# Two-layer attention and expert kernel: the next job's first expert pieces ahead of the last job's end, two accumulators, a new order of steps

## The chip, the cores and the metric

One Trainium2 core runs the whole program. The metric is the device time of one execution in microseconds; the profile beside it is one execution, recorded on that core.

## The reference

The input is 16 rows of 128 tokens of width 128, with a context of 77 tokens for each row. Four layers add to it, one after the other:

```
x = x + softmax(norm(x) ctx^T) ctx                        # A
x = x + attention with expert-mixed Wq, Wk, Wv of norm(x) # B: 4 experts, mean-pooled gate, top 2
x = x + rotary cross attention of norm(x) on ctx          # C
y = x + norm(causal attention of norm(x))                 # D
h = relu(y W1[e] + b1[e]); eo = h W2[e] + b2[e]           # 8 experts, FF = 512
out = y + norm(sum_e combine[:, e] * eo[e])               # top 2 of 8 by gate, all 8 computed
```

The last two lines are called the experts here. All eight are computed for every token and weighted by `combine`, which is zero but for two.

## The kernel before

The 16 rows are cut into 8 jobs of two rows (256 tokens). Layers A to D of a job are a chain of 67 steps (`way`); five such chains, lanes 0 to 4, are under way at a time, so lanes 0, 1 and 2 run two jobs and lanes 3 and 4 one. Lane 5 (`MOE`) runs the experts of job 0, 1, ... 7 in turn, and lane 6 splits the weights once. The table `ORDER` has a digit for each step of the program: the lane whose next step stands there. Every engine goes through this one list and issues its share of each step, in order, and waits on semaphores where it must. A second table, `TAKEN`, says which of the eight PSUM banks each step gets.

The experts of a job are 32 hidden units of 128 in 16 pieces. A piece `moe n` is:

- on TensorE the up products of units 2n and 2n+1 into one bank (six matmuls, lines 776 to 778, in half precision with `w1hi`, `w1lo` and the two halves `yhi`, `ylo` of y), and then the down products of units 2n-4 and 2n-3, two pieces behind: an even unit in full precision (line 713), an odd one as three products of halves (lines 722 and 726);
- on ScalarE two relus into the ring `hT` (line 929);
- in the step `halve n`, the high half of the odd unit on VectorE (line 1161, a cast) and the low half on GpSimd (line 1286; in job 7 on VectorE, line 1164).

After four units VectorE adds the expert's product, weighted, into `acc` (`take_up`, line 1063). A job begins with `moe_start`: a matmul of the weighted bias (line 767, which needs `combT`, made by the step `D.cT` with lines 639 and 1057), copied by ScalarE into `acc` (line 922). It ends with `moe_end`: the last four down products, the last two take-ups, mean and variance on VectorE (lines 1070 and 1073) and the scale on GpSimd (lines 1205 to 1212); and with `moe_out` (normalised by ScalarE, line 861; finished by GpSimd, lines 1308 and 1310; in job 7 by VectorE) and `store`. There is one `acc`, so ScalarE waits before line 922 until line 861 has read it:

```
elif kind == "moe_start":
    after(act, s_zF, g)
    act.wait_ge(s_accinit, g + 1)
```

In the lanes, a step `M` is four row maxima on VectorE (line 1139), `D.yT`, `D.lg` and `top` lead from y to the experts' weights, and `ylo` (line 1297) is the last thing a job's first up product needs. GpSimd ranks the gate's values in `D.lg` (lines 1220 to 1227).

Of the kernel before, what the change touches and what calls it, by code (L numbers as in the profile page):

```python
# [16 lines left out]
E0, E1, FF = 4, 8, 512  # L17
# [67 lines left out]
def way(lane):  # L85
# [31 lines left out]
    "0120410021403104201401240213406301342310223666064101066402100206616041210042313100421020214002201300"  # L117
    "2114230113240014102312010622140141202416360014321014043102100304423223106143201013240231310013314103"
    "2311042313013210360434114203200142200133021023420141224013255515513512555035355021510521045502133505"
    "1505555240325531154553205350155215023351042215513402402153205253402555500552055145135015530410425431"  # L120
    "0420155213045505125051143205451555200504542155501152311502354155550315250523451503255254252145335502"
    "4431125553205252512555142555250312205351053250250124055552055025015125552450515052044125554525051124"
    "2505550555521405555250515140551552550051555525551255510220101052501501525051252552555201555255150512"
    "5525555115555152521555551251155525155515255251555555522155555552555522552555255525525555555555255555"
    "255555555555555555555555555555555555555"
# [4 lines left out]
    "0123456701234567012345670123456701234567012340567105234671025734612570461257043612516720453176420531"  # L130
    "7604523176204573462057134620571436201547326015432160543271065423710246571042567301542673504217635042"
    "7135643271657432615734026154702561470256314270562314035621403756124073560124375264031752640167524051"
    "6372406513724501374256401327651403764510347652410376532410653721065342715042371504237503462073542073"
    "1542307152630761502613450621734506217351062715406127546301275460124765071254371025143760514376510437"
    "6015371602751640257164023516401263450312657031625473162547031625470367254067142506715420715432057413"
    "2045127604512760431276340247630527630524763526473152764105127604513276413247650324760524316702453167"
    "4023416702356172035614203571420572140576240657210657321506742165074321653074653021765302761503276153"
    "4763157426153072615310752641037206431520467315204673520463152074615230462153745632170563427056314720"
    "7631420756142370516427035614702536147023564172036547"
# [3 lines left out]
def uses(step):  # L143

    kind = step[0]
    if kind in ("stack", "M", "E"):
        return NQ
    if kind == "moe":
        return 1 + int(step[2] > 0 and step[2] % 2 == 0)
    if step[2:] == ("B.mix",):  # L150
        return SPS
    return int(kind in ("hop", "moe_start", "moe_end") or kind == "PV" and step[3] == 0)


def rounds(lane):

    return 1 if lane == PRE else JOBS if lane == MOE else len(range(lane, JOBS, LANES))


def schedule():  # L160
# [5 lines left out]
    for c in ORDER:  # L166
# [7 lines left out]
        for slot in range(uses(step)):  # L174
# [16 lines left out]
def build(nc, x, ctx, turned, pack, rows, half, w1, w2, b2, out):  # L191
    with ExitStack() as stack:
# [16 lines left out]
        b2f = sb("b2f", [96, SPS * D])  # L209
# [83 lines left out]
        acc = sb("acc", [128, SPS, D])  # L293
# [6 lines left out]
        zF = outb  # L300

# [38 lines left out]
        s_accinit, s_acc = sem("s_accinit"), sem("s_acc")  # L340
# [32 lines left out]
        def vacated(g, step, slot):  # L373
# [11 lines left out]
            if kind == "moe":  # L385
                if slot:
                    return s_acc, (E1 + 1) * g + step[2] // 2 + 1
                return s_relu, 2 * (n + 1)
            if kind == "moe_start":
                return s_acc, (E1 + 1) * g + 1  # L390
            if kind == "moe_end":
                return s_acc, (E1 + 1) * (g + 1)
# [14 lines left out]
        def emptied(e):  # L407

            return (("moe", MOE, 2 * e + 2), 1) if e < E1 - 1 else (("moe_end", MOE), 0)

        def products(j, e):

            return bank(j, *emptied(e))
# [69 lines left out]
        def _(sp):  # L483
# [26 lines left out]
            for dst, src in ((w2f, w2), (b2f, b2)):  # L510
                sp.dma_start(dst[:], src).then_inc(s_moe, 16)

            for g, st in STEPS:
# [13 lines left out]
                elif kind == "store":  # L527
                    sp.wait_ge(s_outb, g + 1)
                    sp.sem_inc(s_passed, 1)
                    sp.dma_start(out[g * SPS:(g + 1) * SPS].rearrange("b t d -> t b d"), outb[:]  # L530
# [4 lines left out]
        def _(pe):  # L535
# [171 lines left out]
            def down(j, k):  # L707
                e, c = divmod(k, CH)
                o = take_bank(pe, j, *emptied(e)) if c == 0 else products(j, e)
                if k % 2 == 0:  # L710
                    pe.wait_ge(s_relu, j * UNITS + k + 2)
                    for i in range(SPS):
                        last = mm(o[:, i * D:(i + 1) * D], hT[:, k % HRING, i * T:(i + 1) * T], w2f[:, k, :],  # L713
# [20 lines left out]
            for g, st in STEPS:  # L734
# [23 lines left out]
                elif kind == "moe_start":  # L758
                    s = g % LANES
                    if g == 0:  # L760
                        pe.wait_ge(s_moe, N_MOE * 16)
                        pe.wait_ge(s_w1lo, SPLITS)
# [640 lines left out]
```

## Time and profile before

| | |
|---|---|
| median of 3 runs | 473.28 us (470.6 to 474.01) |
| the profiled execution's own time | 472.13 us |
| its span, first to last instruction | 470.3 us |
| mean granted TensorE clock | 0.979 |
| TensorE busy | 430.8 us (92% of the span) |

The profiled execution took 1.8 us more than its span. Its time lies between the lowest and the median run. A busy share is the time in which an engine had an instruction under way; that of matmuls overlaps, since the next one starts before the last has ended.

### The profile page before, as it was taken

The page shows a single profiled execution, that of the slowest core. Times are in us where ns is not written, and L with a number is a line of the kernel's source. Part 1 is how long each engine was busy: PE and PEld are TensorE (multiplying, and loading weights), DVE is VectorE, ACT ScalarE, POOL GpSimd, SP SyncE. Part 2 cuts the span into 40 slices and gives each one's busy share as a digit, 9 for nine tenths or more (in the row PEclk, how much of TensorE's full clock was granted, in tenths as well). Part 3 has the DMA queues.
Part 4 walks back from the last instruction along what each step waited for, and adds up shares of the span by engine and source line. Part 5 has one row for each costly group of instructions (what it writes and reads, how often), then busy time and mean ns, then how long its engine had stood idle before and what let it go on. Part 6 is the DMA issues. An engine that isn't in the chain of part 4 may idle for free.

```text
span 470.3 us, 19012 instructions
## 1 busy us (share of the span) xinstructions
PE 430.8 (92%) x7773; PEld 361.9 (77%) x7773; DVE 357.1 (76%) x1074; ACT 337.3 (72%) x831; POOL 263.6 (56%) x527
## 2 busy tenths in 40 slices
PE   7867887988789999999999999999999999999795
PEld 5745565666667889787888888888888989889694
DVE  5589998997888788698968787777847839555565
ACT  2576776988879767986789778777687495675452
POOL 3594453151348776658564557675565856777500
PEclk9797998999999999999999999999999999999998
DMA  6940000000000000000000000000000000000000
GB/s 184 392 163 1 9 3 8 10 3 5 3 3 14 2 15 3 14 3 3 13 3 15 4 3 3 13 3 4 3 14 2 4 13 3 3 13 2 11 1 13
DMA packets 8028, 11.53 MB, mean 25 GB/s; under 512 B 600, under 2 KB 7304, under 8 KB 7560
## 3 DMA queue, kind: packets, MB, share of 16 engines
q1 hardware_dynamic: 7944, 10.32, 6.6%
q8 instruction: 63, 1.03, 0.9%
q14 instruction: 21, 0.17, 0.1%
HBM read 9.27 MB, written 1.05 MB: 22 GB/s over the span
## 4 chain that ended last, share of the span: by engine, by line
PE 61%; DVE 19%; POOL 10%; ACT 5%; issue 3%; SPq 1%; DMA 1%; POOLq 0%; DVEq 0%; ACTq 0%
PE bk L713 9%; PE bk L702 7%; DVE m L1139 6%; PE bk L776 5%; PE bk L722 5%; PE bk L778 4%; PE bk L777 4%; PE bk L688 3%; PE bk L726 3%; ACT w1f L907 2%; PE bk L681 2%; PE bk L658 2%; PE bk L621 2%; PE bk L674 2%; PE bk L606 1%
## 5 line engine op out<-in xcount | busy, mean ns | idle before, releaser
L929 ACT ACTIVATE hT<-bk,pk 128x256 f32<-128x256 f32 x256 | 106.4, 481 | 39.4 <-PE bk L778 39.1
L907 ACT ACTIVATE w1f<-bk 128x512 f32<-128x512 f32 (+1 forms) x192 | 98.5, 602 | 21.8 <-PE bk L688 21.6
L1139 DVE TENSOR_REDUCE m<-bk 128x4 f16<-128x512 f32 (+1 forms) x192 | 105.3, 616 | 5.8 <-PE bk L688 5.2
L1286 POOL TENSOR_TENSOR w2f<-hT,w2f 128x256 f16<-128x256 f32 x112 | 75.6, 681 | 53.0 <-DVE w2f L1161 52.9
L713 PE MATMUL bk<-w2f,hT 128*128 128x128 f32 x512 | 79.2, 277 | 1.6 <-ACT hT L929 1.5
L1161 DVE CAST w2f<-hT 128x256 f16<-128x256 f32 x128 | 46.3, 366 | 34.6 <-ACT hT L929 33.9
L776 PE MATMUL bk<-yhi,w1hi 128*128 128x256 f16 x256 | 70.1, 274 | 0.0
L713 PEld LDWEIGHTS bk<-w2f,hT 128*128 128x128 f32 x512 | 67.2, 191 | 3.7 <-ACT hT L929 1.7
L778 PE MATMUL bk<-yhi,w1lo 128*128 128x256 f16 x256 | 69.8, 273 | 0.0
L777 PE MATMUL bk<-ylo,w1hi 128*128 128x256 f16 x256 | 69.8, 272 | 0.0
L702 PE MATMUL bk<-w1f,val 128*32 128x128 f32 (+1 forms) x1536 | 52.3, 278 | 1.2 <-ACT w1f L907 0.9
L688 PE MATMUL bk<-qk 32*128 32x128 f16 (+2 forms) x1536 | 46.0, 215 | 7.3 <-DVE m L1139 3.6
L702 PEld LDWEIGHTS bk<-w1f,val 128*32 128x32 f32 (+1 forms) x1536 | 40.4, 111 | 9.5 <-issue 3.8
L1063 DVE SCALAR_TENSOR_TENSOR acc<-bk,comb,acc 128x128 f32<-128x128 f32 x128 | 38.3, 340 | 7.6 <-PE bk L726 7.6
L688 PEld LDWEIGHTS bk<-qk 32*128 32x128 f16 (+1 forms) x1536 | 32.9, 98 | 12.8 <-issue 4.9
L722 PE MATMUL bk<-w2hi,w2f 128*128 128x128 f16 x256 | 42.3, 219 | 0.0
L882 ACT ACTIVATE qk<-bk 128x512 f16<-128x512 f32 x72 | 37.8, 606 | 5.3 <-PE bk L658 5.2
L1241 POOL TENSOR_SCALAR ve<-mv 128x2 f32<-128x2 f32 x40 | 9.5, 239 | 56.1 <-DVE mv L1073 55.8
L726 PE MATMUL bk<-w2hi,w2f 128*128 128x128 f16 x256 | 35.3, 219 | 1.0 <-POOL w2f L1286 0.6
L722 PE MATMUL bk<-w2f 128*128 128x128 f16 x192 | 31.7, 219 | 0.0
L1246 POOL TENSOR_TENSOR rstd<-ve,neghalf 128x2 f32<-128x2 f32 x40 | 29.5, 738 | 0.4
L776 PEld LDWEIGHTS bk<-yhi,w1hi 128*128 128x128 f16 x256 | 25.5, 99 | 5.4 <-issue 1.4
(177 smaller groups left out, 972.9 us busy)
## 6 DMA issues: line engine op xcount, KB each, us to landing
w1f<-in_w SPq DMA_DIRECT2D x1, 2048.0 KB, 14.7
w2f<-in_w SPq DMA_DIRECT2D x1, 2048.0 KB, 17.3
pk<-in_pack SPq DMA_DIRECT2D x1, 1690.0 KB, 7.6
xin<-in_x SPq DMA_DIRECT2D x8, 128.0 KB, 2.4
out<-outb SPq DMA_DIRECT2D x8, 128.0 KB, 1.8
ctxT<-in_turned SPq DMA_DIRECT2D x8, 77.0 KB
cin<-in_ctx SPq DMA_DIRECT2D x8, 77.0 KB
hf<-in_half SPq DMA_DIRECT2D x1, 416.0 KB, 10.3
```

The source lines that it names most:

```text
L688: last = mm(o, qs if q_first else ks, ks if q_first else qs, start=q_first and L != "D", stop=L != "D" or t == NT - 1)
L702: last = mm(o[32 * t:32 * t + 32, (2 * i + a) * T:(2 * i + a + 1) * T], val[s][0:nk, m, SHIFT * r:SHIFT * r + 32], probs[0:nk, ring(n, q), ...
L713: last = mm(o[:, i * D:(i + 1) * D], hT[:, k % HRING, i * T:(i + 1) * T], w2f[:, k, :], start=c == 0 and i == 0, stop=False, skip_group_ch ...
L722: mm(o[:, i * D:(i + 1) * D], hi[:, i * T:(i + 1) * T], w, start=False, stop=False, skip_group_check=True)
L726: last = mm(o[:, i * D:(i + 1) * D], lo[:, i * T:(i + 1) * T], w2hi[:, k // 2, :], start=False, stop=c == CH - 1, skip_group_check=True)
L776: mm(o[:, m * W:(m + 1) * W], hi, yhi[s][:], start=True, stop=False)
L777: mm(o[:, m * W:(m + 1) * W], hi, ylo[s][:], start=False, stop=False)
L778: last = mm(o[:, m * W:(m + 1) * W], lo, yhi[s][:], start=False, stop=True)
L907: act.activation(probs[0:nk, ring(n, q), :], bank(g, st, q)[0:nk, :], ACT.Exp, scale=SCALE[L]).then_inc(s_exp, 1)
L929: act.activation(hT[:, k % HRING, :], bank(g, st)[:, m * W:(m + 1) * W], ACT.Relu, bias=P("b1")[:, k:k + 1]).then_inc(s_relu, 1)
L1139: dve.tensor_reduce(m8[s][:, i, NT * q:NT * (q + 1), 0], bank(g, st, q)[:, 0:NT * nk].rearrange("p (t k) -> p t k", t=NT), X_AXIS, ALU.max ...
L1286: pool.tensor_tensor(hlo(u), hT[:, k % HRING, :], hhi(u), ALU.subtract).then_inc(s_hlo, 1)
```

## The change

The way of lane 5 is written anew. A job's last four down products go with the first two up products of the next job: piece 0 of job g+1 carries units 28 and 29 of job g, piece 1 units 30 and 31. The end of job g (`moe_end`) comes behind piece 1 of job g+1, the bias of job g+1 (`moe_start`) behind its piece 2, and the output of job g behind its piece 3. Lane 5 gets a ninth round, which only ends job 7. There are two `acc`, used in turn, so the bias copy of job g waits for the output of job g-2. The ring `hT` runs on over the jobs. The wait for `ylo` stands before piece 0. `b2f` lies in `outb`, which is not used that early, and a semaphore of its own (`s_started`) tells of the bias copy. Both tables are new: 875 digits in place of 839. The instructions are the same in kind and number on every engine (6501 matmuls, 1074 on VectorE, 798 on ScalarE, 523 on GpSimd).

```diff
     if lane == MOE:
-        return ([("moe_start", lane)] + [(kind, lane, n) for n in range(PIECES) for kind in ("moe", "halve")]
-                + [("moe_end", lane), ("moe_out", lane), ("store", lane)])
+        pieces = [[("moe", lane, n), ("halve", lane, n)] for n in range(PIECES)]
+        pieces[1] += [("moe_end", lane)]
+        pieces[2] += [("moe_start", lane)]
+        pieces[3] += [("moe_out", lane), ("store", lane)]
+        return [step for piece in pieces for step in piece]
...
 ORDER = (
-    "0120410021403104201401240213406301342310223666064101066402100206616041210042313100421020214002201300"
+    "0120401013042104103410410643020231244102626606101066001022306662414012010431123040213020214002013200"
...
 def rounds(lane):
-    return 1 if lane == PRE else JOBS if lane == MOE else len(range(lane, JOBS, LANES))
+    return 1 if lane == PRE else JOBS + 1 if lane == MOE else len(range(lane, JOBS, LANES))
...
-        acc = sb("acc", [128, SPS, D])
+        acc = [sb(f"acc{n}", [128, SPS, D]) for n in range(2)]
...
+    b2f = outb[0:96].rearrange("p i d -> p (i d)")
...
                 elif kind == "moe":
                     s, n = g % LANES, st[2]
-                    o = take_bank(pe, g, st)
...
+                    if g < JOBS:
+                        if n == 0:
+                            if g == 0:
+                                pe.wait_ge(s_w1lo, SPLITS)
+                            pe.wait_ge(s_y16[s], 2 * (g // LANES + 1))
+                        o = take_bank(pe, g, st)
...
-                    if n > 1:
+                    if g < JOBS and n > 1:
                         down(g, 2 * n - 4)
                         down(g, 2 * n - 3)
-                elif kind == "moe_end":
-                    for k in range(UNITS - 4, UNITS):
-                        down(g, k)
+                    elif g > 0 and n < 2:
+                        down(g - 1, UNITS - 4 + 2 * n)
+                        down(g - 1, UNITS - 3 + 2 * n)
...
-                elif kind == "moe_out" and g < JOBS - 1:
-                    act.wait_ge(s_rstdF, g + 1)
-                    after(act, s_store, 16 * g)
-                    normalise(zF, acc, rstdF, shiftF).then_inc(s_zF, 1)
-                elif kind == "moe_start":
-                    after(act, s_zF, g)
+                elif kind == "moe_out" and 0 < g < JOBS:
+                    act.wait_ge(s_rstdF, g)
+                    after(act, s_store, 16 * (g - 1))
+                    normalise(zF, acc[(g - 1) % 2], rstdF, shiftF).then_inc(s_zF, 1)
+                elif kind == "moe_start" and g < JOBS:
+                    after(act, s_zF, g - 1)
                     act.wait_ge(s_accinit, g + 1)
...
+                elif kind == "moe" and st[2] % 2 == 0 and (g > 0 if st[2] == 0 else g < JOBS and st[2] > 2):
+                    take_up(*((g - 1, E1 - 2) if st[2] == 0 else (g, st[2] // 2 - 2)))
+                elif kind == "moe_end" and g > 0:
+                    take_up(g - 1, E1 - 1)
```

How the two tables move instructions is seen at three places. The first is TensorE at the passage from job 6 to job 7, where no lane has work left but `D.cT` of lane 2. Before, the last low-half product of job 6 is followed by `D.cT`, the bias and four up products of job 7 with no down product between (the first rows of them):

```order
L726 MATMUL bk<-w2hi,w2f 128x128 x2
L639 MATMUL bk<-hf,halved 96x128
L767 MATMUL bk<-b2s,combT 128x256
L776 MATMUL bk<-yhi,w1hi 128x256
L777 MATMUL bk<-ylo,w1hi 128x256
L778 MATMUL bk<-yhi,w1lo 128x256
```

After the change (lines 781 to 783 are the up products, 717 to 730 the down products, 643 is `D.cT`):

```order
L783 MATMUL bk<-yhi,w1lo 128x256
L717 MATMUL bk<-w2f,hT 128x128 x2
L726 MATMUL bk<-w2hi,w2f 128x128
L726 MATMUL bk<-w2f 128x128
L726 MATMUL bk<-w2hi,w2f 128x128
L726 MATMUL bk<-w2f 128x128
L730 MATMUL bk<-w2hi,w2f 128x128 x2
L643 MATMUL bk<-hf,halved 96x128
L781 MATMUL bk<-yhi,w1hi 128x256
L782 MATMUL bk<-ylo,w1hi 128x256
L783 MATMUL bk<-yhi,w1lo 128x256
```

Up product 0 of job 7 now stands ahead of the last downs of job 6 and of `D.cT`, and the bias is gone from this place to behind piece 2.

The second is ScalarE at the same passage, with what each instruction waits for. Before:

```order
L929 ACTIVATE hT<-bk5,pk 128x256 [waits s_down,s_up]
L929 ACTIVATE hT<-bk5,pk 128x256 [waits s_down]
L861 ACTIVATE outb<-acc,shiftF,rstdF 128x128 [waits s_store,s_rstdF]
L861 ACTIVATE outb<-acc,shiftF,rstdF 128x128
L922 ACTIVATE acc<-bk4 128x256 [waits s_accinit,s_zF]
L929 ACTIVATE hT<-bk7,pk 128x256 [waits s_down,s_up]
L929 ACTIVATE hT<-bk7,pk 128x256 [waits s_down]
```

After:

```order
L937 ACTIVATE hT<-bk2,pk 128x256 [waits s_down,s_up]
L937 ACTIVATE hT<-bk2,pk 128x256 [waits s_down]
L930 ACTIVATE acc1<-bk4 128x256 [waits s_accinit,s_zF]
L937 ACTIVATE hT<-bk5,pk 128x256 [waits s_down,s_up]
L937 ACTIVATE hT<-bk5,pk 128x256 [waits s_down]
L869 ACTIVATE outb<-acc0,shiftF,rstdF 128x128 [waits s_store,s_rstdF]
L869 ACTIVATE outb<-acc0,shiftF,rstdF 128x128
L937 ACTIVATE hT<-bk0,pk 128x256 [waits s_down,s_up]
```

The output of job 6 no longer stands ahead of the first relu of job 7, but behind its fourth piece's.

The third is VectorE where the experts of job 0 begin. Before, from the step ahead of the first cast on:

```order
L1139 TENSOR_REDUCE m<-bk 128x4 x4
L1161 CAST w2f<-hT 128x256
L1042 RECIPROCAL rden<-bk 128x32
L1043 TENSOR_TENSOR xn<-bk,rden 128x256
L1161 CAST w2f<-hT 128x256
L1070 BN_STATS stats<-xn 128x6 x2
L1073 BN_AGGR mv<-stats 128x2 x2
L1139 TENSOR_REDUCE m<-bk 128x4 x4
L1021 TENSOR_TENSOR xnT<-bk,xnT 128x256
L1161 CAST w2f<-hT 128x256 x2
```

After:

```order
L1172 CAST w2f<-hT 128x256
L1150 TENSOR_REDUCE m<-bk 128x4 x4
L1081 BN_STATS stats<-xin 128x6 x2
L1084 BN_AGGR mv<-stats 128x2 x2
L1143 CAST qk<-bk 128x2x256
L1172 CAST w2f<-hT 128x256
L1050 RECIPROCAL rden<-bk 128x32
L1051 TENSOR_TENSOR xn<-bk,rden 128x256
L1150 TENSOR_REDUCE m<-bk 128x4 x4
L1029 TENSOR_TENSOR xnT<-bk,xnT 128x256
L1172 CAST w2f<-hT 128x256
L1150 TENSOR_REDUCE m<-bk 128x4 x4
```

The first cast moved ahead of a group of four row maxima, and such groups stand closer behind it: six between the first and the ninth cast, where two stood.

## Rows read from the trace of the kernel before

**Rows 1.** The page's head and its part 1: busy time of each engine.

```profile
span 470.3 us, 19012 instructions
PE 430.8 (92%) x7773; PEld 361.9 (77%) x7773; DVE 357.1 (76%) x1074; ACT 337.3 (72%) x831; POOL 263.6 (56%) x527
```

**Rows 2.** Busy time by stage: PE, PEld, DVE, ACT, POOL; then granted clock, DMA.

```profile
20.00:150.00 130.00, 108.47 (x2386) 79.35 (x2385) 115.08 (x310) 101.74 (x244) 60.54 (x131) 0.96 0.09 31
150.00:170.00 20.00, 19.38 (x309) 16.97 (x307) 16.35 (x56) 16.40 (x42) 16.33 (x32) 1.00 0.03 9
160.00:410.00 250.00, 246.79 (x4615) 215.43 (x4613) 189.21 (x574) 188.61 (x464) 159.88 (x314) 1.00 0.02 6
200.00:240.00 40.00, 39.84 (x639) 34.42 (x637) 35.96 (x101) 30.00 (x80) 27.54 (x56) 1.00 0.02 6
410.00:430.00 20.00, 19.03 (x218) 17.05 (x219) 9.71 (x32) 14.02 (x35) 15.73 (x29) 1.00 0.03 9
430.00:450.00 20.00, 16.76 (x180) 15.26 (x178) 11.99 (x40) 10.09 (x25) 8.96 (x18) 1.00 0.03 8
450.00:460.00 10.00, 10.00 (x114) 9.52 (x113) 6.54 (x21) 5.81 (x15) 0.00 (x0) 1.00 0.00 0
```

**Rows 3.** Timeline of the passage from job 6 to job 7 (idle before, releaser).

```profile
437.53 0.61 DVE L1063 SCALAR_TENSOR_TENSOR acc<-bk,comb,acc 128x128 f32<-128x128 f32 x2 [1.22 <-PE bk L726]
...
438.70 0.25 DVE L1073 BATCH_NORM_AGGREGATE mvF<-statsF 128x2 f32<-128x6 f32 x2
...
439.04 0.23 POOL L1205 TENSOR_SCALAR shiftF<-mvF 128x2 f32<-128x2 f32 x1 [2.09 <-DVE mvF L1073]
439.11 0.28 PE L767 MATMUL bk<-b2s,combT 96*128 96x256 f16 x1 [1.56 <-DVE combT L1057]
...
440.66 0.88 ACT L861 ACTIVATE outb<-acc,shiftF,rstdF 128x128 f32<-128x128 f32 x2 [4.92 <-POOL shiftF L1207]
...
442.82 0.68 PE L713 MATMUL bk<-w2f,hT 128*128 128x128 f32 x4 [1.47 <-ACT hT L929]
...
443.94 0.28 PE L726 MATMUL bk<-w2hi,w2f 128*128 128x128 f16 x2 [0.21 <-DVE w2f L1164]
```

**Rows 4.** Timeline, two pieces of job 6 in a row on TensorE.

```profile
431.17 0.27 PE L776 MATMUL bk<-yhi,w1hi 128*128 128x256 f16 x1
...
431.28 0.27 PE L777 MATMUL bk<-ylo,w1hi 128*128 128x256 f16 x1
...
432.61 0.27 PE L776 MATMUL bk<-yhi,w1hi 128*128 128x256 f16 x1
```

**Rows 5.** Timeline: `ylo` of job 7, then the next down product.

```profile
434.98 0.67 POOL L1297 TENSOR_TENSOR ylo<-qk,yhi 128x256 f16<-128x256 f32 x1
...
435.48 0.66 PE L713 MATMUL bk<-w2f,hT 128*128 128x128 f32 x4
```

**Rows 6.** Timeline, the bias of job 6.

```profile
410.29 0.28 PE L767 MATMUL bk<-b2s,combT 96*128 96x256 f16 x1 [0.32 <-DVE combT L1057]
```

**Rows 7.** First and last up product (line 776), and the first cast (line 1161).

```profile
L776 PE MATMUL bk<-yhi,w1hi x256: 269/273/283, 148.6 to 461.6; 128*128 128x256 f16 x128
L1161 DVE CAST w2f<-hT x128: 259/294/803, 150.0 to 462.7; 128x256 f16<-128x256 f32 x128
```

**Rows 8.** VectorE by shape: busy us, mean ns, then idle before.

```profile
L1139 DVE TENSOR_REDUCE m<-bk 128x4 f16<-128x512 f32 x128 | 79.3, 687 | 3.7 <-PE bk L688 3.1
L1161 DVE CAST w2f<-hT 128x256 f16<-128x256 f32 x128 | 46.3, 366 | 34.6 <-ACT hT L929 33.9
L1063 DVE SCALAR_TENSOR_TENSOR acc<-bk,comb,acc 128x128 f32<-128x128 f32 x128 | 38.3, 340 | 7.6 <-PE bk L726 7.6
L1139 DVE TENSOR_REDUCE m<-bk 128x4 f16<-128x308 f32 x64 | 25.9, 474 | 2.2 <-PE bk L688 2.1
```

**Rows 9.** Timeline, the ninth piece of job 0 and the last low-half product.

```profile
166.75 0.27 PE L776 MATMUL bk<-yhi,w1hi 128*128 128x256 f16 x1
...
464.30 0.28 PE L726 MATMUL bk<-w2hi,w2f 128*128 128x128 f16 x2
```

More of the change, by code:

```diff
@@ L148, in uses @@
     if kind == "moe":
-        return 1 + int(step[2] > 0 and step[2] % 2 == 0)
+        ends = step[2] % 2 == 0 and (g > 0 if step[2] == 0 else g < JOBS)
+        return int(g < JOBS) + int(ends)
+    if kind == "moe_start":
+        return int(g < JOBS)
     if step[2:] == ("B.mix",):
         return SPS
-    return int(kind in ("hop", "moe_start", "moe_end") or kind == "PV" and step[3] == 0)
+    return int(kind == "hop" or kind == "PV" and step[3] == 0)
 def rounds(lane):
-    return 1 if lane == PRE else JOBS if lane == MOE else len(range(lane, JOBS, LANES))
+    return 1 if lane == PRE else JOBS + 1 if lane == MOE else len(range(lane, JOBS, LANES))
 def schedule():
@@ L173, in schedule @@
         counts[step[0]] = number[g, step] + 1
-        for slot in range(uses(step)):
+        for slot in range(uses(step, g)):
             b = int(next(banks))
@@ L509, in _ @@
             sp.dma_start(w1f[:], w1).then_inc(s_w1in, 16)
-            for dst, src in ((w2f, w2), (b2f, b2)):
-                sp.dma_start(dst[:], src).then_inc(s_moe, 16)
+            for dst, src in ((w2f[:], w2), (b2f, b2)):
+                sp.dma_start(dst, src).then_inc(s_moe, 16)
             for g, st in STEPS:
@@ L526, in _ @@
                     load_rows(g + 1, s)
-                elif kind == "store":
-                    sp.wait_ge(s_outb, g + 1)
+                elif kind == "store" and g > 0:
+                    sp.wait_ge(s_outb, g)
                     sp.sem_inc(s_passed, 1)
-                    sp.dma_start(out[g * SPS:(g + 1) * SPS].rearrange("b t d -> t b d"), outb[:]
+                    sp.dma_start(out[(g - 1) * SPS:g * SPS].rearrange("b t d -> t b d"), outb[:]
                                  ).then_inc(s_store, 16)
@@ L708, in down @@
                 e, c = divmod(k, CH)
-                o = take_bank(pe, j, *emptied(e)) if c == 0 else products(j, e)
+                o = take_bank(pe, *emptied(j, e)) if c == 0 else products(j, e)
                 if k % 2 == 0:
@@ L1060, in take_up @@
                 dve.wait_ge(s_down, j * UNITS + (e + 1) * CH)
-                dve.wait_ge(s_acc, j * (E1 + 1) + e + 1)
+                if e == 0:
+                    dve.wait_ge(s_started, j + 1)
+                else:
+                    dve.wait_ge(s_acc, j * E1 + e)
                 for i in range(SPS):
-                    last = dve.scalar_tensor_tensor(out=acc[:, i, :], in0=products(j, e)[:, i * D:(i + 1) * D],
-                                                    scalar=comb[j % LANES][:, i, e:e + 1], in1=acc[:, i, :],
+                    last = dve.scalar_tensor_tensor(out=acc[j % 2][:, i, :], in0=products(j, e)[:, i * D:(i + 1) * D],
+                                                    scalar=comb[j % LANES][:, i, e:e + 1], in1=acc[j % 2][:, i, :],
                                                     op0=ALU.mult, op1=ALU.add)
@@ L1156, in _ @@
                     dve.tensor_tensor(lo_of_w2(n), odd_of_w2(n), hi_of_w2(n), ALU.subtract).then_inc(s_w1lo, 1)
-                elif kind == "halve":
+                elif kind == "halve" and g < JOBS:
                     k = 2 * st[2] + 1
@@ L1303, in _ @@
                         scales(mvF, veF, rstdF, shiftF).then_inc(s_rstdF, 1)
-                elif kind == "moe_out" and g < JOBS - 1:
-                    s = g % LANES
-                    pool.wait_ge(s_zF, g + 1)
-                    after(pool, s_store, 16 * g)
+                elif kind == "moe_out" and 0 < g < JOBS:
+                    job = g - 1
+                    s = job % LANES
+                    pool.wait_ge(s_zF, job + 1)
+                    after(pool, s_store, 16 * job)
                     link(pool.tensor_tensor(outb[:], zF[:], rows_of("g2"), ALU.mult))
-                    pool.wait_ge(s_base[s], g // LANES + 1)
+                    pool.wait_ge(s_base[s], job // LANES + 1)
                     pool.tensor_tensor(outb[:], outb[:], base[s][:], ALU.add).then_inc(s_outb, 1)
```

128 lines of the change are left out of this document (60 added, 68 removed).

## Prediction

> **What bounds the kernel now.** I read the head of the page first, then busy time by stage, and then the timeline where TensorE pauses. TensorE is busy 430.8 of 470.3 us [rows 1], so all that a new order of the same instructions can win is part of 39.5 us of idle time, and the table by stage says where that lies [rows 2]. From 20 to 150 us, before the experts run, TensorE idles 130 - 108.47 = 21.5 us while VectorE works 115.08 of 130, a share of 0.885: VectorE is the engine to wait for there. The first up product starts at 148.6 [rows 7], and from then on TensorE hardly rests: 3.2 us idle in the 250 us from 160 to 410, none from 450 to 460. Two stretches stand out late: 0.97 us idle from 410 to 430 and 3.24 from 430 to 450. The last 6.0 us, from the last low-half product at 464.30 [rows 9] to the end of the span, are the last take-up, the mean and variance, the output and the store of job 7, which nothing is left to hide; the change leaves them as they are.
>
> The sum is made against the profiled execution, 472.1 us, of which 1.8 lie outside the span. The median of the runs is 1.2 us higher, a quarter of a per cent; about 1% (4.7 us) is what a measurement of this kernel can tell from no change.
>
> **The passage from job 6 to job 7.** The whole of the 3.24 us is here, in three waits [rows 3]. First 1.56 us until the bias matmul: it needs `combT`, which VectorE copies only behind the last take-ups and the mean and variance of job 6. Then TensorE runs four up products without a down product, because none is ready, and stops for 1.47 us on the first relu: ScalarE stood 4.92 us before line 861, which waits for GpSimd's scale of job 6 (439.04 to 440.66, 1.6 us), and the relus are queued behind it. Then 0.21 us for the first low half. A record of a matmul lasts 0.27 us where the next starts after 0.11 [rows 4], so each pause hides another 0.16: 3.24 + 3 x 0.16 = 3.7 us. The change takes all three causes away. The bias comes behind piece 2, `D.cT` ahead of piece 1, line 861 behind piece 3, and the last downs of job 6 have up products between them. What is late next is `ylo`: up product 0 of job 7 now comes where the first of the last four downs began, at 435.48, and `ylo` was done at 434.98 + 0.67 = 435.65 [rows 5]. `top` stands behind the same piece as before, so 0.2 to 0.3 us are given back; `D.lg` is now three pieces ahead of `top` and not five (three pieces are 3 x 1.44 = 4.3 us [rows 4]), and if the ranking needs longer a further piece, 1.4 us, could go. I take 3.7 - 0.3 = **3.4 us gained**, with 2.0 as the low end.
>
> On ScalarE the bias copy waits for the bias matmul with the relus of piece 3 queued behind it. TensorE issues that matmul right behind piece 2, whose downs last longer than its relus, and up product 3 comes after it anyway: nothing lost, at most the 0.4 us of the copy. The wait for the output of job g-2 is met a whole job earlier.
>
> **The other passages.** From job 5 to 6 the same waits show in small: 0.32 us before the bias matmul [rows 6], in a stretch with 0.97 us idle. Work of lanes 1 and 2 covers the rest. `D.cT` of job 6 now stands two pieces ahead. I take **0.8 us gained**, bounds 0 and 1.2 (the 0.97 and what two records hide). The five passages before it lie in the 250 us with 3.2 us idle in all, so I put them at nothing; the cover is lane work, which is still there.
>
> There is a cost to weigh here. GpSimd's scale of job g, 1.6 us, was behind all low halves of job g and ahead of the first of job g+1. It is now behind low half 1 and ahead of low halves 2 and 3 of job g+1. VectorE's take-up, mean and variance took 1.4 us (437.53 to 438.95) and the scale 1.6 [rows 3]. Behind up product 1 come its downs, 1.44 - 0.65 = 0.8 us, then these two, some 0.3 of waits between engines, and low half 2, of `ylo`'s shape and so 0.7 us [rows 5]: 4.8 us. TensorE asks for it in the downs of piece 4, which are 5.2 us behind the same point by 1.44 a piece. The slack is 0.4 us, an estimate from these durations; lane work on TensorE adds to it, lane work on VectorE and GpSimd takes from it. I take 0, and up to the whole 1.6 us a passage as the bound.
>
> **The start and the first expert job.** Ahead of the first up product the new order has 238 lane steps in place of 244. The six that moved behind it cost VectorE 3.3 us by the means of its rows, half of it a group of four row maxima of layer C (25.9 / 16 = 1.6 us [rows 8]), the rest a cast of `stack`, a mean and variance and a subtraction. At VectorE's share of 0.885 that is 3.7 us: first up product at 148.6 - 3.7 = 144.9.
>
> This is not all gain, since the work comes back behind it, and more. Up to the ninth cast the old order has three groups of row maxima, all of layer C (one of them ahead of the first cast), the new one four of layer C and two of layer D at 79.3 / 32 = 2.5 us: 11.4 against 4.9 us. Counting every row of VectorE with its mean, the new order has done 6.0 us more VectorE work by the ninth piece. TensorE's work is the same there within 0.5 us. From the first cast to the seventh, which the downs of piece 8 need, I count 20.0 us on VectorE (five groups of row maxima 9.0; six casts of 46.3 / 128 = 0.36, 2.2; two take-ups of 38.3 / 64 = 0.6, 1.2 [rows 8]; the rest, of means and variances, casts and sums, 7.6).
>
> The first cast then comes at 150.0 - 3.7 = 146.3 [rows 7]. If VectorE never pauses, the seventh comes at 166.3; at the share of 0.90 that it held from 200 to 240 while TensorE was busy 39.84 of 40 us [rows 2], at 168.5. The old kernel's ninth piece asked for its downs at 166.75 + 0.65 = 167.4 [rows 9]. So the stretch ends between 1.1 us earlier and 1.1 us later, and **I take 0**. The far bounds: if VectorE is never waited for, TensorE's own work gives -1.3 us; if VectorE stays at 0.885 and TensorE cannot run ahead of it, 6.0 / 0.885 = +6.8 us.
>
> The remaining 21.5 us of idle TensorE before 150 us depend on some hundred swaps of neighbouring steps. The trace of before does not show how they fall; I put them at 0 and 4 us to either side, a fifth of that idle time.
>
> **Sum.** 472.1 - 3.4 - 0.8 + 0 + 0 = **467.9 us**.
>
> **The rivals.**
> (a) The wait comes back on GpSimd. For it: the slack of 0.4 us, and GpSimd busy 15.73 of 20 us from 410 to 430 [rows 2]. Against it: in most passages lane work on TensorE lies between the pieces. It decides from 0.7 us a passage, where six passages eat the 4.2 us gained. At 0.8 the time is 467.9 + 4.8 = 472.7, no change; at the full 1.6 it is 467.9 + 9.6 = 477.5, slower by 0.9 to 1.1%. Job 7 has its low halves on VectorE, so its passage stays out.
> (b) The crowd on VectorE behind the first up product holds TensorE at its bound: 467.9 + 6.8 = 474.7, slower, by less than 1%. It decides from 4.2 us. Against it speak the 0.90 just named and the following eight pieces, which have less VectorE work than TensorE work.
> (c) The new order packs the start better: 4 us of the 21.5 idle come in, 463.9. For it: VectorE has up to 2 us less work ahead of it at equal TensorE work between 60 and 115 us of the latter, which is more room for a late row maximum.
> (d) TensorE's busy time from 160 to 410 hides waiting, and the new order takes some out. Its weight loads fill 9.52 of 10 us where experts run alone, and 215.43 of 250, or 0.862, from 160 to 410 [rows 2]; were the whole difference waiting, it would be 250 x (1 - 0.862 / 0.952) = 23.6 us. A quarter of it gives 462. Against it: the lanes' matmuls load small weights, so the share need not mean waiting. The Trainium skill, Perfetto Trace Analysis, section Identifying the Most-Contended Engine, says that matmul busy time tells little about how near TensorE is to its limit and that the busy share of the weight loads is the measure; by that rule the 246.79 of 250 above is no proof of a full engine, and this rival would be likelier than I make it.
>
> **How the numbers follow.** Forecast, 467.9 with 2.5 us to either side: 0.56. (a) 0.14, (b) 0.10, (c) 0.14, (d) 0.06. Predicted is 467.9. Faster by over 1% means below 468.5: a good half of the forecast (0.30) and nearly all of (c) and (d) (0.19), 0.49. Slower by over 1% means above 478.0: the end of (a), and (a) and (b) together, 0.06. The remaining 0.45 is within 1%. The range runs from (c), 463.5, to just under (b), 474.0; what lies outside is (d), the upper half of (a) and part of (b).
>
> **What the changed profile would show.** Job 7's first up product follows job 6's last pieces with under 0.5 us of idle time, and TensorE from 430 us to the last down product is busy but for that. ScalarE no longer waits 4.9 us at the output of job 6. The first up product starts near 145 us and the ninth piece near 167; TensorE has idle time among the first eight pieces, ended by VectorE's row maxima or casts. Last low-half product to the end stays at 6 us. The prediction is wrong if line 730 waits for GpSimd at each passage (a), if the ninth piece comes after 170 us (b), or if the first comes well before 143 (c).

## The result and the profile after

The changed kernel takes 468.0 us (median of 4 runs, 467.45 to 468.97), the kernel before 473.6 (4 runs, 470.6 to 474.98): a ratio of 0.988 with a 95% interval of 0.985 to 0.992. A second comparison, of 6 and 29 runs, gives 0.991 (0.988 to 0.994). The prediction was 467.9, in a range of 463.5 to 474.0. The profiled execution took 468.14 us with a span of 466.3, 4.0 shorter than before's. So the size is right. The forecast gain of 4.2 us, made against one profiled execution, stands beside 5.6 and 4.3 us by the two comparisons. Of the steps, the last two passages hold, the start does not, and one term was missing altogether.

The head and part 1 of the page of after, which answer to [rows 1]:

```profile
span 466.3 us, 19009 instructions
PE 431.1 (92%) x7773; PEld 363.8 (78%) x7773; DVE 359.2 (77%) x1074; ACT 337.7 (72%) x831; POOL 263.7 (57%) x527
```

TensorE is busy as long as before, 431.1 against 430.8 us. The 4.0 us are idle time. Busy time of after by stage (PE, PEld, DVE, ACT, POOL, then granted clock and DMA), to be read against [rows 2]:

```profile
20.00:150.00 130.00, 108.79 (x2323) 79.77 (x2326) 111.90 (x299) 98.34 (x239) 57.13 (x126) 0.93 0.09 31
150.00:170.00 20.00, 18.81 (x341) 15.76 (x334) 19.36 (x61) 16.60 (x43) 13.90 (x24) 1.00 0.03 9
160.00:260.00 100.00, 97.63 (x1870) 83.75 (x1868) 84.47 (x255) 78.66 (x201) 67.26 (x136) 1.00 0.03 7
260.00:410.00 150.00, 149.76 (x2781) 133.24 (x2779) 104.72 (x320) 114.40 (x274) 96.34 (x181) 1.00 0.02 6
410.00:430.00 20.00, 20.00 (x222) 19.04 (x221) 12.81 (x42) 12.81 (x33) 15.96 (x30) 1.00 0.03 9
430.00:450.00 20.00, 19.56 (x218) 18.38 (x217) 14.71 (x45) 12.37 (x31) 10.08 (x20) 1.00 0.03 8
```

The two middle stages of before, which [rows 2] has as one:

```profile
160.00:260.00 100.00, 99.36 (x1918) 85.53 (x1917) 81.43 (x244) 78.94 (x203) 65.76 (x132) 1.00 0.03 8
260.00:410.00 150.00, 147.43 (x2699) 129.90 (x2697) 107.78 (x331) 109.67 (x262) 94.12 (x182) 1.00 0.02 5
```

Width less PE busy gives TensorE's idle time. From 430 to 450 us it goes from 3.24 to 0.44, from 410 to 430 from 0.97 to nothing, from 260 to 410 from 2.57 to 0.24. From 160 to 260 it rises from 0.64 to 2.37. Before 150 us it is the same, 21.5 and 21.2, but the granted clock of that stage is 0.93 in place of 0.96. The last low-half product comes 6.0 us before the end, as in before [rows 9].

The passage from job 6 to job 7 in the timeline of after, the answer to [rows 3]:

```profile
435.58 0.28 PE L781 MATMUL bk<-yhi,w1hi 128*128 128x256 f16 x1 [0.44 <-POOL ylo L1308]
...
439.96 0.27 PE L768 MATMUL bk<-b2s,combT 96*128 96x256 f16 x1
...
440.68 0.23 POOL L1216 TENSOR_SCALAR shiftF<-mvF 128x2 f32<-128x2 f32 x1 [2.36 <-DVE mvF L1084]
...
442.42 0.88 ACT L869 ACTIVATE outb<-acc,shiftF,rstdF 128x128 f32<-128x128 f32 x2 [0.65 <-POOL shiftF L1218]
```

The bias matmul has no idle time ahead of it now. ScalarE stands 0.65 us before the output of job 6, not 4.92. The only pause that TensorE has left here is the 0.44 us for `ylo`. The first and last up product, the low-half products and the ninth piece of job 0, against [rows 7] and [rows 9]:

```profile
L781 PE MATMUL bk<-yhi,w1hi x256: 269/273/283, 149.0 to 457.6; 128*128 128x256 f16 x128
```

```profile
L730 PE MATMUL bk<-w2hi,w2f 128*128 128x128 f16 x256 | 35.2, 219 | 0.0
```

```profile
170.73 0.27 PE L781 MATMUL bk<-yhi,w1hi 128*128 128x256 f16 x1
```

Line 730 never waits (the last column), which rules out rival (a). The first piece comes at 149.0, not at 144.9, and the ninth at 170.7, 4.0 us later than before.

**The clock, which no step had.** Between 20 and 150 us TensorE ran at 1.2 GHz for 10.2 us in before (34.0 to 40.9, 75.0 to 78.4) and for 17.1 in after (32.5 to 42.8, 138.4 to 145.2). Two windows of before, then the same two of after:

```profile
125.00:138.00 13.00, 10.44 (x316) 7.93 (x316) 12.12 (x34) 9.79 (x22) 6.39 (x12) 1.00 0.01 3
138.00:148.00 10.00, 9.23 (x247) 7.00 (x247) 7.67 (x26) 9.44 (x23) 5.10 (x14) 1.00 0.01 3
```

```profile
125.00:138.00 13.00, 10.19 (x320) 7.62 (x321) 11.88 (x30) 11.23 (x26) 7.18 (x13) 1.00 0.01 3
138.00:148.00 10.00, 9.48 (x190) 7.42 (x186) 6.22 (x20) 5.81 (x15) 3.35 (x11) 0.66 0.01 3
```

From 125 to 138 us the two kernels look alike. Then the clock of after falls, and with TensorE just as busy it gets through 190 matmuls where before does 247.

### The profile page after: what moved, and what is told of

It is laid out like the page before. It is cut to its first block, busy times and chain, and to the rows that moved or that the text cites. A ratio compares the mean times of both kernels' runs of the same rounds, so it can differ in the third digit from the quotient of the medians.

```text
span 466.3 us, 19009 instructions
## 1 busy us (share of the span) xinstructions
PE 431.1 (92%) x7773; PEld 363.8 (78%) x7773; DVE 359.2 (77%) x1074; ACT 337.7 (72%) x831; POOL 263.7 (57%) x527
## 4 chain that ended last, share of the span: by engine, by line
PE 65%; DVE 18%; ACT 6%; POOL 5%; issue 3%; SPq 1%; DMA 1%; POOLq 0%; DVEq 0%; ACTq 0%
PE bk L717 10%; PE bk L706 8%; DVE m L1150 6%; PE bk L781 6%; PE bk L726 5%; PE bk L783 5%; PE bk L782 5%; PE bk L692 4%; ACT w1f L915 3%; PE bk L730 3%; PE bk L685 2%; PE bk L678 2%; PE bk L625 2%; PE bk L560 2%; PE bk L610 2%
## 5 line engine op out<-in xcount | busy, mean ns | idle before, releaser
L717 PE MATMUL bk<-w2f,hT 128*128 128x128 f32 x512 | 78.4, 276 | 0.0
L1172 DVE CAST w2f<-hT 128x256 f16<-128x256 f32 x128 | 49.0, 385 | 30.8 <-ACT hT L937 30.4
```

The lines of the kernel that those rows point to most:

```text
L717: last = mm(o[:, i * D:(i + 1) * D], hT[:, (j * UNITS + k) % HRING, i * T:(i + 1) * T], w2f[:, k, :], start=c == 0 and i == 0, stop=False, ...
```

## The experiments

The time of one kernel varies from run to run with its mean granted clock, so each run's clock is used too. One line per kernel with a common slope, through all 195 runs of this study, gives 2.2 us less (95%: 2.0 to 2.5) for 0.01 more of mean clock, with a scatter of 0.9 us. The fifth column of the table puts each kernel at the same clock by that line. The last column leaves the start out: it is the time from the first up product to the last (the matmul `bk<-yhi,w1hi`), for one profile of each, two of after. The two profiles of before's order and that of old_banks agree in it within 0.2 us, the two of after within 1.0.

| kernel | ratio to before, 95% interval | runs, mean us | mean clock | us at clock 0.975 | first to last up product, us |
|---|---|---|---|---|---|
| before | 1 | 76, 472.9 | 0.978 | 473.5 | 313.1 |
| before_again | 1.0003, 0.997 to 1.003 | 12, 472.4 | 0.978 | 473.0 | 313.0 |
| after, after_again | 0.988, 0.985 to 0.992; 0.991, 0.988 to 0.994 | 10, 467.8 | 0.970 | 466.7 | 308.7; 307.7 |
| tail_over | 0.9916, 0.989 to 0.994 | 12, 468.5 | 0.977 | 468.9 | 309.0 |
| tail_late | 0.9941, 0.991 to 0.997 | 12, 469.3 | 0.975 | 469.3 | 309.1 |
| tail_bias | 1.0007, 0.998 to 1.004 | 12, 473.9 | 0.975 | 473.9 | 313.9 |
| early7 | 0.9930, 0.989 to 0.997 | 7, 469.8 | 0.973 | 469.3 | 310.0 |
| over_fixed | 1.0040, 1.001 to 1.007 | 12, 475.2 | 0.978 | 476.0 | 315.3 |
| old_banks | 1.0012, 0.9985 to 1.004 | 12, 473.5 | 0.978 | 474.2 | 313.2 |
| scale_twice | 0.9981, 0.996 to 1.0003 | 12, 472.0 | 0.968 | 470.6 | 310.8 |
| fill_late | 0.9854, 0.982 to 0.989 | 6, 466.2 | 0.974 | 465.9 | 307.4 |
| ylo_fill | 0.9828, 0.979 to 0.986 | 6, 465.2 | 0.976 | 465.3 | 307.0 |
| ylo_fill_all | 0.9805, 0.977 to 0.984 | 6, 464.2 | 0.987 | 466.9 | 307.0 |

Over 467 us, 0.01 of the mean clock is 9.3 us at 1.2 GHz in place of 2.4. It goes with 2.2 us here, a quarter of those 9.3. The Trainium skill, TensorE: Matmul & The Clock Gate, section Terms, puts the loss at about the time spent at the lower clock times the share of the clock that is missing, which at half the clock is half of that time. By that formula, an estimate, the 9.3 us would cost 4.7, twice what these runs show.

**Is the clock a trait of the order?** Both kernels again, unchanged.

> The kernel before, unchanged, to see the granted clock of each of its runs. The profiled run of before had TensorE at 1.2 GHz for 10.2 us between 20 and 150 us (34.0 to 40.9 and 75.0 to 78.4), that of after for 17.0 (32.5 to 42.8 and 138.4 to 145.2). If the two orders differ in this, before's runs have a mean clock near 0.979 and after's near 0.969; if it is chance from run to run, the two sets overlap. Time: 473.6, ratio 1.00.

> The changed kernel, unchanged, beside the others of this call: 468 us, ratio 0.988. Mean clock of its runs near 0.969 if the longer stretch at 1.2 GHz belongs to the new order, spread between 0.96 and 0.98 if it is chance.

The two sets overlap (0.965 to 0.990 for before, 0.964 to 0.978 for after), but the means differ by 0.008, which is worth 1.8 us. In the second profile of after the clock is low from 139.2 to 146.0 again, in the second of before it is not.

**The last passage alone.** In the code of after, each job's first pieces follow a mode; the lanes' steps keep before's order and banks:

```diff
+MODES = ("old",) * 7 + ("over", "old")    # tail_late: "late" in place of "over"
+        if MODES[g] == "old":
+            pieces[0] = end + output + begin + pieces[0]
+        elif MODES[g] == "late":
+            pieces[0] = end + pieces[0]    # the four downs of job g-1 in end
+            pieces[2] += begin
+            pieces[3] += output
+        else:
+            pieces[1] += end               # two downs each behind up products 0 and 1
+            pieces[2] += begin
+            pieces[3] += output
```

> Before's order and banks everywhere but at the passage from job 6 to job 7, which gets the overlap: last four downs of job 6 behind up products 0 and 1 of job 7, bias behind piece 2, output of job 6 behind piece 3, two accumulators. Theory of the prediction: the passage is worth 3.4 us whatever the order elsewhere, so 473.6 - 3.4 = 470.2, ratio 0.993, and the three pauses of 1.56, 1.47 and 0.21 us are gone from its trace. Rival, the searched order of the lanes does it: under 1 us gained, ratio above 0.998, the pauses come back somewhere else before the end.

> As the run before it, but the last four downs of job 6 stay ahead of up product 0 of job 7, as in the kernel before; only the bias (behind piece 2) and the output of job 6 (behind piece 3, with the second accumulator) are late. It takes the overlap of the downs away and leaves the two waits away. Theory of the prediction: the bias wait (1.56) and the output's hold on ScalarE (1.47) are the loss, so about 3.0 of the 3.4 us remain: 470.6, ratio 0.9935. Rival, the downs between the up products are what fills the pause: TensorE runs up products 0 to 2 without a down, waits for the first relu, and 1.5 us or more come back, so 472 or more, ratio 0.9965.

tail_over gains 4.0 us by its ratio (472.5 x 0.0084; 2.7 to 5.2) and 4.1 from first to last up product, where 3.4 were expected. Its trace has no pause of TensorE from 430 to 460 us, and that of tail_late hardly one. First tail_over, from 410 us on, then tail_late:

```profile
410.00:430.00 20.00, 19.09 (x280) 16.77 (x278) 10.30 (x36) 12.48 (x32) 13.85 (x26) 1.00 0.03 9
430.00:460.00 30.00, 30.00 (x335) 28.32 (x334) 21.36 (x66) 18.55 (x45) 11.48 (x22) 1.00 0.02 6
```

```profile
430.00:460.00 30.00, 29.98 (x334) 28.30 (x333) 20.82 (x66) 18.09 (x45) 10.79 (x20) 1.00 0.02 6
```

The bias matmuls of tail_over and tail_late; no idle time stands behind either:

```profile
442.32 0.28 PE L791 MATMUL bk<-b2s,combT 96*128 96x256 f16 x1
```

```profile
441.24 0.27 PE L791 MATMUL bk<-b2s,combT 96*128 96x256 f16 x1
```

So the passage is worth its price in before's own order, and the late bias and late output account for nearly all of it. What the downs between the up products add at this place, 0.4 us at equal clock and 0.1 in the last column, is within the scatter.

**Do the three waits add up?** Before, with the bias of job 7 alone moved behind piece 2 (`pieces[0] = end + output + pieces[0]`, `pieces[2] += begin`).

> Before's order, with the bias of job 7 alone moved behind its piece 2; the last downs and the output of job 6 stay where they were. It asks whether the three waits of the passage are a sum, as the prediction added them (1.56 + 1.47 + 0.21). If they are, the bias wait alone gives 1.6 us, ratio 0.9965. Rival: they lie behind one another, since the relus are held until the output of job 6 has run (to 441.54 in before) whenever the up products come; TensorE then starts the up products 1.6 us earlier and waits 3.0 us for the first relu, and nothing is gained, ratio 1.000.

The rival is right. The wait of 1.56 us is gone, and the one behind it has grown to 2.88, nearly its 1.47 and 1.56 together. ScalarE, and then TensorE, in the timeline of tail_bias:

```profile
441.69 0.88 ACT L898 ACTIVATE outb<-acc,shiftF,rstdF 128x128 f32<-128x128 f32 x2 [4.92 <-POOL shiftF L1249]
```

```profile
443.43 0.82 PE L743 MATMUL bk<-w2f,hT 128*128 128x128 f32 x4 [2.88 <-ACT hT L966]
```

The relus start when the output of job 6 has run, whenever their up products come. The time alone would not settle it, since the clock fell behind this pause (last section); the length of the wait does. Moving the bias is worth something only once the output no longer stands in front of them.

**The output early again.** After, with the output of job 6 right behind its last take-up (`pieces[1] += end + output` at that passage).

> The changed kernel with one thing undone at the passage from job 6 to 7: the output of job 6 on ScalarE stands right behind its last take-up, where a single accumulator would need it, and no longer behind piece 3. In the trace of after, GpSimd's scale of job 6 ends at 442.4 us, the relus of piece 2 begin at 439.4 and its downs are asked for at 442.2 (up product 4 at 441.5 and 0.65). Theory: ScalarE stands still until 442.4, the relus of piece 2 come 3.8 us later and are done at 444.2, so TensorE waits about 2.0 us at piece 4; the time is 2 us above that of after at the same clock, ratio near 0.994. Rival, the overlap of the downs alone keeps TensorE fed: under 0.5 us, ratio as after's, 0.988 to 0.991.

```profile
441.87 0.88 ACT L895 ACTIVATE outb<-acc,shiftF,rstdF 128x128 f32<-128x128 f32 x2 [3.52 <-POOL shiftF L1246]
```

```profile
443.61 0.68 PE L740 MATMUL bk<-w2f,hT 128*128 128x128 f32 x4 [1.71 <-ACT hT L963]
...
444.69 0.28 PE L753 MATMUL bk<-w2hi,w2f 128*128 128x128 f16 x2 [0.17 <-DVE w2f L1201]
```

In the trace of early7 ScalarE stands 3.52 us and TensorE 1.71 + 0.17, near the 2.0 expected; at equal clock the run is 2.6 us above after. Two down products per piece do not cover the output, so it has to stand later. The run keeps both accumulators and moves only the output; whether one accumulator would do, with the output behind piece 3 and the bias copy right behind it, was not run (the first take-up of a job comes with its piece 4).

**The overlap without the new order.** All passages overlap, the lanes and pieces in before's order (`MODES = ("over",) * 9`).

> The overlap at all passages, two accumulators, but the order of the lanes' steps and of the pieces among them is before's (only the bias, the end and the output of each job move with the overlap); the banks are dealt out anew, to the one that comes free first. Theory of the prediction: passages before the last two are hidden by lane work, whatever the order, so the gain is that of the last two, 3.4 to 4.2 us, ratio 0.991. Rival, the searched order is needed: two pieces of each job hold a bank of the last take-ups longer and GpSimd's scale comes in front of the low halves, so pieces wait in the middle of the kernel; 473 us or more, ratio 1.000 or above, with TensorE's pauses between 200 and 410 us, where before has 3.2.

> Before's order with nothing moved, and its banks dealt out anew by the rule used for the overlap at all passages (the bank that comes free first). A control for that run, which was slower than before by 0.4%: if the banks are the reason, this one is as slow, ratio 1.003 or above; if the overlap in the old order of the lanes is, this one is as before, ratio 1.000 within 0.003.

over_fixed is 0.4% slower than before (interval 0.1 to 0.7%) and 6.7 us above tail_over. The control with the same rule for banks is 0.1% above before, within its interval, so the banks explain at most a part. The middle of over_fixed, and what TensorE waited for most from 150 to 410 us:

```profile
160.00:260.00 100.00, 95.71 (x1866) 81.96 (x1865) 77.23 (x236) 76.56 (x191) 61.42 (x125) 1.00 0.02 7
260.00:410.00 150.00, 144.24 (x2618) 127.35 (x2616) 105.02 (x323) 109.32 (x265) 94.05 (x180) 1.00 0.02 6
```

```profile
PE bk L659 <- DVE qk L1140: 1.9, 2, 1.2
PE bk L651 <- DVE xn L1077: 1.0, 1, 1.0
PE bk L708 <- ACT w1f L941: 1.0, 1, 1.0
```

TensorE idles 10.1 us from 160 to 410, where before has 3.2. The waits are mostly for VectorE and ScalarE in steps of the lanes; a low half of the experts accounts for 0.3 us of them. The last passage still has its gain (0.01 us idle from 430 to 450); the earlier ones lose it and more. Which of the lanes' steps the later take-ups push back was not taken apart.

**GpSimd's slack.** After, with the scale of each job but the last computed twice:

```diff
+                        link(scales(mvF, veF, rstdF, shiftF))
                         scales(mvF, veF, rstdF, shiftF).then_inc(s_rstdF, 1)
```

> The changed kernel with GpSimd's scale of every job but the last computed twice, 1.6 us more between low half 1 and low half 2 of the next job. It measures the slack on which rival (a) of the prediction rests, which put it at 0.4 us and the price of a late low half at up to 1.6 us a passage, 9.6 in all. In the trace of after, low half 2 is done 0.06 us (job 1), 1.72, 4.66, 2.80, 3.21 and 0.17 us (job 6) before TensorE asks for it, low half 3 0.9 to 2.9 us. Theory: only the passages to jobs 1 and 6, and in part to 4, have to wait, 3 to 5 us in all, ratio 0.997 to 1.000. If the slack is as small as the prediction's estimate everywhere: 1.2 us at six passages, 7 us, ratio 1.004. If TensorE's lane work takes it up: under 1 us.

```profile
421.19 0.29 PE L730 MATMUL bk<-w2hi,w2f 128*128 128x128 f16 x2 [1.40 <-POOL w2f L1297]
...
448.72 0.68 PE L717 MATMUL bk<-w2f,hT 128*128 128x128 f32 x4 [0.64 <-ACT hT L937]
```

3.4 to 4.7 us more than after by the ratios, 3.9 at equal clock: the size is as expected. Of the places, job 6 is (1.40 us). Jobs 1 and 4 show no pause, and at job 7 the later output holds the relus for 0.64, which was not expected. These two pauses make 2.0 us, and from first to last up product the run is 2.2 to 3.1 us above after; where the rest of the 3.9 lies was not found. So rival (a)'s mechanism is real at the last passages. At job 6, where the slack was 0.17 us, the change stops just short of it.

**Holding the clock.** After, with filling matmuls (256 columns, results overwritten, of the kind that the kernel issues at its start already) in TensorE's pauses: 38 from 118 to 138 us in fill_late, at ten steps.

```diff
+FILLS = {(0, ('stack', 1, 'D')): 5, (0, ('M', 1, 'D', 0)): 6, (0, ('PV', 2, 'C', 0)): 6, ...}
+            def spare(o, g, st):
+                fill(o, FILLS.get((g, st), 0))     # bank taken first, then filled, then the step's waits
```

> The changed kernel with 38 matmuls of the warming kind (256 columns, results overwritten) in TensorE's pauses between 118 and 138 us, ahead of the wait that ends each pause. Theory: the 6.8 us at 1.2 GHz from 138.4 to 145.2, which both profiles of after have and those of before have not, follow from these pauses; with them filled the clock stays at 2.4 GHz there, the mean clock of the runs rises from 0.970 to 0.978, and the time falls by 1.5 to 2 us (the runs so far give 2.3 us for 0.01 of mean clock): 466, ratio 0.987. Rival, the clock falls all the same, or falls elsewhere: mean clock 0.970 and no gain, or up to 1 us lost where the filling runs over the end of a pause.

fill_late in the two windows shown above of before and after:

```profile
125.00:138.00 13.00, 12.81 (x341) 9.74 (x339) 12.03 (x32) 11.20 (x24) 7.18 (x13) 1.00 0.02 4
138.00:148.00 10.00, 8.71 (x210) 6.57 (x209) 8.23 (x26) 8.17 (x22) 5.15 (x13) 1.00 0.01 3
```

The clock stays up at 138 us, and the mean time is 1.6 us below after's. The mean clock rose by 0.004, half of what was expected. Its profile has 13.7 us at 1.2 GHz between 24 and 42 us, those of after and after_again 10.2 and 16.8 between 20 and 43 us; why the mean rose no further stays open. The intervals of the two ratios overlap, so the gain is likely rather than shown. That filling the pauses keeps the clock up at 138 is shown: the four profiles of the new order without fillings (after, after_again, early7, scale_twice) all have a stretch at 1.2 GHz that begins between 138 and 141 us, the three with fillings have none there. Why before keeps its clock with pauses much alike stays open.

**A version that beats both.** The filling, and in `top` GpSimd makes `ylo` ahead of its wait for `comb`; up product 0 waits for `ylo` alone, `D.cT` for both.

```diff
+                    pool.wait_ge(s_read[s], read(g, "D.yT"))
+                    pool.tensor_tensor(ylo[s][:], yT[s], yhi[s][:], ALU.subtract).then_inc(s_y16[s], 1)
                     pool.wait_ge(s_comb[s], g + 1)
```

> The changed kernel with the 38 filling matmuls between 118 and 138 us, and with GpSimd making the low half of job g's activations ahead of its wait for the combine weights, not behind it; the first up product then waits for that half alone. In after TensorE waits 0.44 us for it at the passage to job 7, which the prediction put at 0.3. If that is all there is, 0.4 to 0.6 us less than with the filling alone: 465.4, ratio 0.984 to 0.985, and the pause at 435 us is gone from the trace. Rival: GpSimd takes the 0.7 us away from the low halves that follow, and nothing is gained.

> As the run before it, with 145 filling matmuls in the pauses from 28 to 148 us in place of 38 from 118 on. If pauses bring the clock down in the first 60 us as they do at 138, the stretches at 1.2 GHz between 20 and 45 us (10 to 17 us in the runs so far) shrink, the mean clock rises by 0.005 or more and the time falls by another 1 to 2 us: 464, ratio 0.981. Rival: the start is bound by VectorE and the filling only delays TensorE there: no gain, up to 2 us lost.

In ylo_fill the pause at 435 us is gone, and the time is 0.6 us below fill_late at equal clock, as expected but inside the scatter. ylo_fill_all (144 fillings; the text above says 145) has the lowest time, 464.4 us in the median, ratio 0.9805, though its interval overlaps that of ylo_fill. Its profile has 6.8 us at 1.2 GHz between 20 and 150 us, from 21.7 on, that of ylo_fill 20.5. Its windows, the first to be read against 0.96 and 0.93:

```profile
20.00:150.00 130.00, 122.74 (x2509) 90.20 (x2509) 113.48 (x309) 101.35 (x245) 58.48 (x127) 0.97 0.09 33
430.00:450.00 20.00, 20.00 (x226) 19.04 (x225) 15.50 (x50) 12.79 (x31) 7.73 (x15) 1.00 0.03 8
```

The mean clock is 0.987, 0.011 above ylo_fill, and the time 1.0 us less where the slope alone would give 2.5. The rest may be the price of the fillings, which was not measured apart.

## Why the prediction was right or wrong

**Passage from job 6 to 7: right, by a sum that need not hold.** 3.4 us were forecast. The pauses shown fell from 3.24 to 0.44 us; with 0.16 hidden in each that is 3.72 - 0.60 = 3.1, and tail_over, where `ylo` is not late, measured 4.0 (2.7 to 5.2). `ylo` came 0.44 us late where 0.2 to 0.3 were put. The working added three waits as if each could be taken away alone, and tail_bias shows that this fails: the bias alone gives nothing. It held because the change removed them together.

**Passage from job 5 to 6: right.** 0.8 was taken, and the 0.97 us of idle time from 410 to 430 are gone. In tail_over, which leaves this passage as it was, TensorE is busy 19.09 of these 20 us, so the gain does not come from the last passage. over_fixed, with this passage overlapped in the old order, has 19.45; how the gain is shared between the overlap and the new order was not settled.

**The five earlier passages: right by accident.** They were put at nothing because lane work covers them "and is still there". over_fixed shows that it is not there by itself: with the lanes in the old order the overlap costs more than the last passage gives. In after TensorE idles 1.73 us more from 160 to 260 and 2.33 less from 260 to 410, so the sum is again near nothing, but the new order of the lanes makes it so.

**GpSimd's scale: the cost of 0 is right.** Line 730 never waits in after, and doubling the scale brings 1.40 us of waiting at job 6. The slack, estimated at 0.4 us, is near that at jobs 1 and 6 (0.06 and 0.17) and 1.7 to 4.7 us at the four others.

**The start and the first expert job: wrong.** Less VectorE work was counted ahead of the first up product, 3.3 us of it, and VectorE's busy time from 20 to 150 us fell by 3.2 (115.08 to 111.90). The step that failed is the division by VectorE's share of 0.885, as if that share were a constant: it fell to 0.861, and the first up product came at 149.0, not 144.9. No gain is seen there at all: the seven profiles with the old order of the lanes have the first up product between 148.0 and 151.0, the four of the new order without fillings between 149.0 and 150.9. A part of the miss may be the clock, which was at 1.2 GHz between 20 and 150 us for 10 to 24 us in the former and 17 to 24 in the latter. With fillings it comes at 147.7 (fill_late), 149.5 (ylo_fill) and 147.1 (ylo_fill_all). What remains, at least 2 us, was not taken apart; it lies within the 4 us left open for the swaps before 150 us. By the text's own mark, a ninth piece after 170 us, rival (b) had come true at 170.73. The crowd on VectorE is there (19.36 of 20 us busy from 150 to 170, 16.35 before), but TensorE idles only 0.57 us more in that stretch: it did lane work meanwhile. The mark was a bad one, since a later piece is no loss where other work goes ahead of it. From the first piece to the ninth it takes 21.7 us, and 22 were forecast (145 to 167), against 18.2 before. So the 0 for the start is luck: the 3.7 us ahead of the first up product were not won, and the 3.7 taken for the crowd behind it were not lost.

**The missing term: the clock.** The new order costs 0.008 of mean clock, 1.8 us by the slope. At equal clock after is 6.8 us below before (473.5 - 466.7), not 4.2. About 4.6 of that are the last passage by tail_over. From first to last up product the two profiles of after are 4.4 and 5.4 us below before's 313.1, tail_over 4.1. So passage 5 to 6 and the new order of the lanes bring 0.3 to 1.3 there, and the remaining 1 to 2 us lie ahead of the first up product or in the scatter.

**Rival (d): not seen.** From the first up product to the last TensorE is busy 305.3 us in before, and 305.1 and 304.9 in the two profiles of after, so the time saved there is idle time. After's busy time includes 66 matmuls of the lanes that before has ahead of it; only what these cost can have gone out as hidden waiting, and it was not measured. The Trainium skill, Perfetto Trace Analysis, section Identifying the Most-Contended Engine, warns that matmul busy time does not show how near TensorE is to its limit, and names the busy share of the weight loads together with the share of the peak arithmetic rate instead. The 23.6 us that the weight loads alone would allow did not go out here; whether they are waiting, no run shows.

So the agreement of 467.9 with 468.0 to 0.1 us is luck. At equal clock the gain was some 2.6 us larger than forecast, the clock took 1.8 back, and no step had either; and the sum started from an execution 1.5 us below the median of before in the first comparison.

## What to carry to other kernels

Before adding up waits that follow one another, ask which of them would still end at the same moment if the one ahead were gone: here one wait of 1.56 us was worth nothing alone. When work is moved across a boundary that other work covers, try the move with that other work left in place; the cover may be part of the change. List the granted clock of every run beside its time, since a reordering that leaves idle time as it was can still change where the clock falls.

## What the runs showed of the hardware

A kernel's own runs differ by up to 6.7 us (470.3 to 477.0 for tail_bias), and most of it goes with the granted clock: 2.2 us for 0.01, with 0.9 us of scatter left.

The clock can fall late, too. After the 2.88 us pause of tail_bias it goes to 1.2 GHz from 443.8 to 447.2 us, and the records of the up products are longer, 0.42 against 0.27 us:

```profile
430.00:443.00 13.00, 10.54 (x114) 9.50 (x112) 6.25 (x24) 5.51 (x14) 8.43 (x17) 1.00 0.00 1
443.00:448.00 5.00, 4.57 (x32) 4.07 (x33) 3.93 (x10) 2.96 (x8) 1.65 (x3) 0.66 0.09 26
```

```profile
438.53 0.27 PE L808 MATMUL bk<-ylo,w1hi 128*128 128x256 f16 x1
...
445.11 0.42 PE L808 MATMUL bk<-ylo,w1hi 128*128 128x256 f16 x1
```

The two pauses of before at the same place, 1.56 and 1.47 us [rows 3], left the clock up in both of its profiles.
